# GpSimd's row sends spread over five context tiles and the scores of the batch after, pads over two batches

**Profiler page.** One profiled execution on the slowest core, in us unless ns is written; L12 is line 12 of the kernel. 1 busy time (PEld: TensorE's weight loads), 2 busy tenths in 40 slices (PEclk: granted clock), 3 DMA queues, 4 the chain that ended last, 5 costly groups with the idle time before them and its releaser, 6 DMA issues.

```text
span 1225.4 us, 25037 instructions
## 1 busy us (share of the span) xinstructions
PE 1068.5 (87%) x7152; PEld 637.1 (52%) x7153; DVE 776.0 (63%) x2083; ACT 655.2 (53%) x1127; POOL 621.2 (51%) x602
## 2 busy tenths in 40 slices
PE   4998989999988999899898704999999899999994
PEld 2544544545445445455453303666666566666662
DVE  4566666756747747767657784443333588888885
ACT  5765755747647558466475332222222366665664
POOL 5145268176375475672772873333333255445554
PEclk9999999999999999999999856999999999999997
DMA  5279264265273272550644986999999999999991
GB/s 155 70 220 319 78 153 121 90 174 147 61 191 97 79 186 82 132 146 12 168 100 137 272 256 143 214 202 204 202 207 200 211 212 238 245 242 226 244 237 60
DMA packets 304233, 206.26 MB, mean 168 GB/s; under 512 B 248592, under 2 KB 252688, under 8 KB 304016
## 3 DMA queue, kind: packets, MB, share of 16 engines
q1 hardware_dynamic: 281744, 133.52, 50.0%
q0 software_dynamic: 22400, 71.62, 17.1%
HBM read 64.61 MB, written 86.48 MB: 123 GB/s over the span
## 4 chain that ended last, share of the span: by engine, by line
PE 31%; DVE 24%; issue 17%; POOL 16%; ACT 4%; SPq 4%; DMA 2%; ACTq 1%; DVEq 0%; POOLq 0%
POOL slot_lists L505 8%; PE s_ps L1213 7%; PE h_ps L1324 7%; PE c_ps L1233 7%; PE y_ps L1340 7%; DVE u L1124 4%; DVE yl L1116 4%; DVE yo L1154 3%; POOL x L530 2%; ACT junk L744 2%; POOL y_lo L517 2%; POOL rstd_c L498 2%; SPq L418 1%; POOL rstd_z L498 1%; DVE st_c L786 1%
## 5 line engine op out<-in xcount | busy, mean ns | idle before, releaser
L1324 PE MATMUL h_ps<-sT,w_hi 128*128 128x256 f16 x1216 | 205.7, 275 | 30.0 <-DMA sT<-slot_lists 26.6
L1233 PE MATMUL c_ps<-y_hi,p_hi 128*128 128x512 f16 x512 | 200.0, 391 | 35.6 <-ACT ctxn L599 35.6
L1233 PE MATMUL c_ps<-y_lo,p_hi 128*128 128x512 f16 x512 | 199.8, 390 | 0.0
L1233 PE MATMUL c_ps<-y_hi,p_lo 128*128 128x512 f16 x512 | 199.2, 389 | 0.0
L1324 PE MATMUL h_ps<-sT,w_lo 128*128 128x256 f16 x608 | 166.8, 274 | 0.0
L505 POOL DMA_INDIRECT slot_lists<-z,slot x128 | 142.6, 1114 | 43.7 <-issue 33.3
L729 ACT ACTIVATE h<-h_ps,b_col 128x256 f32<-128x256 f32 x152 | 63.4, 469 | 162.8 <-PE h_ps L1324 162.8
L551 POOL DMA_INDIRECT lower_sum<-yo,zin x76 | 74.8, 984 | 140.4 <-DVE yo L1110 128.9
L1324 PEld LDWEIGHTS h_ps<-sT,w_hi 128*128 x1216 | 117.6, 99 | 53.9 <-issue 32.9
L599 ACT ACTIVATE ctxn<-c_ps,off_c,rstd_c 128x512 f32<-128x512 f32 x64 | 49.8, 777 | 168.4 <-DVE off_c L795 168.4
L560 POOL DMA_INDIRECT out<-yo,yl x76 | 89.7, 1180 | 96.8 <-DVE yo L1154 82.9
(11 more groups left out here) (171 smaller groups left out, 2147.6 us busy)
## 6 DMA issues: line engine op xcount, KB each, us to landing
yl<-lower_sum SPq DMA_DIRECT2D x38, 520.0 KB, 4.4
xres<-in_L_attn_x SPq DMA_DIRECT2D x64, 256.0 KB, 2.7
y<-in_L_attn_x SPq DMA_DIRECT2D x7, 2048.0 KB, 8.1
stage<-in_L_ffn_w SPq DMA_DIRECT2D x16, 512.0 KB, 5.2
slot_lists<-pad SPq DMA_DIRECT2D x15, 520.0 KB, 5.3
lower_sum<-pad SPq DMA_DIRECT2D x8, 520.0 KB, 6.3
sT<-slot_lists SPq DMA_TRANSPOSE x152
y<-in_L_attn_x SPq DMA_DIRECT2D x4, 512.0 KB, 5.0
```

What stands on the lines that cost most here:

```text
L1233: last = pe.matmul(c_ps[t % 2][:, :], l[:, j, rows], r[:, j, :], start=(j == 0 and i == 0), stop=(j == T - 1 and i == 2))
L1324: last = pe.matmul(into, l, sT[:, c % 6, :, kk, :], start=(k == 0 and i == 0), stop=(k == KD - 1 and i == 2))
```

**Old kernel.**

| what | value |
|---|---|
| time, median of 3 | 1226.98 us (1226.68 to 1227.72) |
| profiled execution: time, span | 1227.22 us, 1225.4 us |
| TensorE busy | 1068.5 us, 87% of the span |
| VectorE, ScalarE, GpSimd busy | 776.0, 655.2, 621.2 us (63, 53, 51%) |
| share of the chain that ended last: TensorE, VectorE, issue, GpSimd | 31, 24, 17, 16% |
| the sends (`slot_lists<-z,slot`, L505), 128 in all | 142.6 us, mean 1114 ns; 8% of the chain |
| TensorE idle before `c_ps` (L1233), released by `ctxn` | 35.6 us |

**Reference program.**

```python
# attention: x = x + LN(ctx)
y = layernorm(x)
attn = softmax(einsum('bid,bjd->bij', y, y), axis=1)
ctx = einsum('bij,bjd->bid', attn, y)
x = x + layernorm(ctx)
# experts: x = x + LN(ffn(z))
z = layernorm(x)
gates = softmax(z @ gate_w); topk_g, topk_i = top_k(gates, 2)
h = gelu(z @ w1[e] + b1[e]); y_e = h @ w2[e] + b2[e]
out = topk_g.sum() * (y_e of the two chosen experts, added)
x = x + layernorm(out)
```

**Change tried.** Behind context tiles 2 to 6 GpSimd sends one tile of the batch before each (tiles 0 to 4). Tiles 5 to 7 are sent one batch later, behind `y_lo` and `rstd_x`, while the scores run. In the last batch the old order stays for the batch before it. The pads are written one list end per context tile over batches 0 and 1, instead of two per tile in batch 0.

```diff
-                    if is_first(b):
-                        for at in pads_at[2 * t:2 * t + 2]:
+                    if isinstance(b, int) and b < 2:
+                        for at in pads_at[T * b + t:T * b + t + 1]:
                             write_pads(at)
...
-            SEND = {2: (0,), 3: (1, 2), 4: (3,), 5: (4, 5), 6: (6, 7)}
+            SEND = {2: (0,), 3: (1,), 4: (2,), 5: (3,), 6: (4,)}
+            SEND_LAST = {2: (0,), 3: (1, 2), 4: (3,), 5: (4, 5), 6: (6, 7)}
...
                 if not is_last(b):
                     power(rstd_x[:, :], var_x[:, :], ln1_var, b + 2, ln1_rstd)
+                if not isinstance(b, int) or b >= 2:
+                    for u in range(5, T):
+                        scatter(b - 2, par, u)
                 for t in range(T):
...
                     if not is_first(b):
-                        for u in SEND.get(t, ()):
+                        for u in (SEND_LAST if is_last(b) else SEND).get(t, ()):
                             if not (is_last(b) and u == T - 1):
                                 scatter(b - 1, 1 - par, u)
```

**Effect.** Run time went down by 3.0%.

The kernel took 1189.87 us (median; 1187.53 to 1193.03) against 1226.83 us of the runs before beside it: 37 us less, a ratio of 0.9701 (95% interval 0.9675 to 0.9726). That is faster, as forecast, but outside the range of 1196 to 1217 us; the forecast saw 21 us of the 37. The profiled execution took 1188.77 us, span 1187.0 us.

A forecast was written before the change was run, and what follows sets the result against it. The prediction took GpSimd to set the pace at the middle context tiles. From 1227 us it subtracted 15 us for the middle tiles and 6 us for the tail, giving 1206 us, between 1196 and 1217.

The forecast's parts named there:

- the middle tiles: Context tiles 3 to 6, batches 1 to 6: two sends fewer behind tile 3 bring tile 6 about 2.5 us earlier, 15 us.
- the tail: Behind context tiles 5 and 6: another 5 us a batch leave GpSimd, of which 6 us in all reach the end.
- The 1 us a batch: Share of the 5 us a batch leaving GpSimd behind tiles 5 and 6 estimated to reach the end.
- the sends beside the scores: Six sends moved beside the scores cost 7.6 us against 14.70 us of idle time before the first rstd_c: nothing.
- its way to the other side: Moved sends run twice as long beside VectorE's score work, 15.2 us, and pads delay batch 1: some 1230 us; slower 0.04.
- the pads as zero: Moving the pads shifts writes to batch 1; taken as zero.

**Why the forecast had the direction right and the size wrong.**

The main cause of the 37 us is that the sends no longer hold GpSimd up behind the context tiles. TensorE then waits less, and it also no longer falls to the low clock (1.2 instead of 2.4 GHz) behind those waits. With the sends alone changed and the pads left as before, the kernel took 1190.4 us, the whole gain; over the six batches concerned its length fell from 509.3 to 472.2 us, 37.1 us. Of these, 15.3 us are time lost at the low clock (17.0 before, 1.7 after), and 21.8 us are all else.

**What held with both places relieved: the waits.** The forecast took 15 us over six batches from the middle tiles (two sends fewer behind tile 3, so that context tile 6 starts 2.5 us earlier) and 6 us from the tail (four sends fewer behind the last context tiles, so that the next batch begins some 1 us earlier). With the low clock's time taken out, the context parts of the six batches (up to the next batch's first score matmul) shrank by 14.4 us, and the scores behind them by 7.4 us, most behind batch 3, where the loop turns: 2.4 us. The 1 us a batch was an estimate without a row behind it, so that its nearness is in part luck.

**What failed: the matmuls behind a wait were taken at full speed.** The forecast counted how much earlier context tile 6 starts, and put what its matmuls themselves would gain at nothing. Both terms of its sum were too small by that: the 15 us of the middle tiles measured 24.6 us, 10.2 us of it low clock, and the 6 us of the tail 12.5 us, 5.1 us of it low clock. Behind a wait of 2.41 us twelve context matmuls took 4.45 us, where twelve others took 2.61 us, at a granted clock of 0.64 over 4.7 us; behind a shorter wait of 1.91 us in the scores it happened again, at 0.63. Each stretch costs 1.7 us, before had ten of them in batches 1 to 6, and the change leaves one. These 15.3 us are the part of the gain that the forecast did not have; the 4.45 us stood in its own rows, unread. The Trainium skill's page "TensorE: Matmul & The Clock Gate" (Part 1: The HAM clock gate) calls 1.2 GHz the state of an idle array, and 2.4 GHz that of a busy one; the rows agree on the two levels, with starts 0.43 us apart against 0.22 us.

That it is the standing still, and not the lateness, was tried by itself: in a kernel that kept the four sends behind tile 3, and with them the 2.41 us wait, ten matmuls whose result nobody reads were put into the wait. Context tile 6 started no earlier, but the low stretch behind it was gone in all six batches, 6.8 us lost became 1.7, and the time went from 1210.5 to 1205.1 us.

**What also failed: the middle tiles' gain does not reach the end by itself.** The forecast added their 2.5 us a batch to the tail's as if the two were independent. With only the order behind the context tiles changed, so that tile 3 had two sends and the later tiles more, the kernel gained just 4 us. The context part of batch 2 shortened by 4.2 us, but GpSimd ended as late as before, and the scores grew by 2.7 us. With only the tail relieved (the four sends behind tile 3 kept, the three last tiles sent beside the next scores) it gained 16 us, and with both 36. Without the low clock's time, the six batches gained 3.6 us from the middle tiles alone, 7.4 us from the tail alone and 21.8 us from both, so that 14.4 us came from the middle tiles only once the tail was relieved. TensorE's lead at the middle tiles is worth something only if GpSimd, which has to send, normalise and then make y_lo, arrives earlier as well.

**What held: the sends beside the scores cost nothing.** Six took 8.2 us instead of the 7.6 forecast (and not the 15.2 of its way to the other side), and of the 14.70 us for which GpSimd was idle before the next batch's first context tile 4.61 are left. With the change the scores behind batch 2, with the six sends, took 39.0 us, and those behind batch 0, where nothing is sent and the clock does not fall, 39.35 us. The place matters, though: with the same three tiles sent right behind the last context tile, ahead of GpSimd's work for the next batch (y_lo and rstd_x) instead of behind it, the kernel took 1216.0 us, and 26 of the 36 us were gone.

**What held in the sum: the pads as zero.** With the pads left as before the kernel took 1190.4 us, against 1189.9 us with them moved. It is a balance and not a nothing, and so luck: batch 0 got 5.4 us shorter (80.67 to 75.27), 3.4 us of it time at the low clock, and batch 1 4.75 us longer (78.00 to 82.75), 1.7 us of it low clock. In either place the chain that ended last has a late transpose of z right behind the pads' issues; that their writes make it late is argued from this order, and no run left the writes out.

What stays open is why, in the kernel with only the tail relieved, the same wait of 2.41 us was followed by the low clock in four batches and not in the two others; the six batches' loss therefore can't be had from one batch times six.

**What to carry to other kernels.**

When a wait of TensorE is to be taken away, read the matmuls right behind it as well: if they are slow and the granted clock of their window is low, the wait costs more than its length (here 2.41 us and 1.7 us more). An in-order engine that feeds another is best relieved over the whole cycle, as what one stage gains can be handed back in the next (here the middle tiles alone brought 4 us, the tail alone 16 us, and both 36 us). Work that may come late goes behind the last thing that others wait for, not just out of the busiest stage (here 1190 us against 1216 us).

**What was not expected of the hardware.**

- Ten useless matmuls in a wait of 2.41 us made a kernel 5.4 us faster (1210.5 to 1205.1 us); behind that wait the granted clock stayed at 1.00, where without them it had fallen to 0.64 in four of six batches.
- A VectorE instruction of 128 x 8 elements took 0.17 us where GpSimd was idle, 0.45 us in the kernel before, where GpSimd was in its operations on 128 x 512 elements as well, and 9.23 us with the three tiles sent behind the last context tile, where eight of those ran back to back (8.94 us) right behind its start. The Trainium skill's page "Trainium Architecture — The Big Picture" (What this means for kernel authors) says that VectorE and GpSimd share a pair of ports as an exclusive lock, not by splitting the bandwidth; the 9.23 us agree with that, and no run here shows which operand it was held for.
